# A fourth buffer for the keys' stacks, and another order of the transfers that fill the stacks

## The diff under test

The keys' stacks get a fourth buffer (`KB = 4`), the queries keep three. The room comes from `OT`, which has two slots in place of four, so that copy n waits for the transposes of the pair before it (`n // 2`). The staging room for routed weights, which lies over the keys' stacks, moves behind the first key buffer, and the row of ones that the keys' stacks get from memory is a third longer. In the loop the twelve transfers of a batch go out in another order: the three of the keys' high part come first, ahead of the wait for the earlier scores, which stands in `a_stack_q` for part 0; then queries high, keys middle, queries middle, queries low, keys low. The order in the prologue stays.

```diff
@@ -63,6 +63,7 @@
 PHASE_TILES = ((0, TA), (TA, NT))
 NV = 11
 XG, OB, QB, VB = NE, 4, 3, 4
+KB = QB + 1
 FIRST_B = (6, 6)
 FIRST = 5
 STAGE = 8
@@ -236,7 +237,7 @@
 
 
         half = QB * NH * S // 2
-        full = QB * (NH + NG) * S // 2
+        full = half + KB * NG * S // 2
         shapes = (("xt", (NT, H)), ("q32", (NQB, 2, QW)), ("qr", (NQB, 2, QW)), ("qp", (2, 3, S)), ("xn", (2, TB, H)),
                   ("xnT", (2, C, S)), ("PT", (2, 3 * 512)))
         area = sb("area", [P, full + sum(int(np.prod(d)) for _, d in shapes)])
@@ -251,7 +252,8 @@
         PTf = PT.rearrange("p a b -> p (a b)")
         qp = views["qp"].rearrange("p a b c -> p (a b c)").bitcast(BF16).rearrange(
             "p (r k i m q) -> p r k i m q", r=2, k=3, i=NQB, m=2)
-        stage = area[:, half:half + NQ * WE].rearrange("p (q n) -> p q n", q=NQ)
+        stage_at = full - QB * NG * S // 2
+        stage = area[:, stage_at:stage_at + NQ * WE].rearrange("p (q n) -> p q n", q=NQ)
         avg = area[:, 0:P]
         zeros = PTf[:, 4 * I:5 * I]
 
@@ -276,7 +278,7 @@
         kr = sb("kr", [NG * D, S])
         kp = JV[0:NG * D, 0:2 * 3 * S].rearrange("p (r k s) -> p r k s", r=2, k=3)
         Qs = area[:, 0:half].bitcast(BF16).rearrange("p (r h i n) -> p r h i n", r=QB, h=NH // 2, i=NQB)
-        Ks = area[:, half:full].bitcast(BF16).rearrange("p (r h s) -> p r h s", r=QB, h=NG)
+        Ks = area[:, half:full].bitcast(BF16).rearrange("p (r h s) -> p r h s", r=KB, h=NG)
         V = sb("V", [P, VB, TB, NG, 2 * D])
         mxa = sb("mxa", [P, 2, NH // 2, NQB])
         nmx = sb("nmx", [P, NH // 2, NQB], BF16)
@@ -284,7 +286,7 @@
         fin = sb("fin", [1, 2])
         hh = PTf[:, 4 * I:6 * I].rearrange("p (r i) -> p r i", r=2)
         J1 = PTf[:, 0:NT * NV * NSB // 2].bitcast(BF16).rearrange("p (t k j) -> p t k j", t=NT, k=NV)
-        OT = sb("OT", [P, 4, S])
+        OT = sb("OT", [P, 2, S])
         wide = xnrT[:].rearrange("p c s -> p (c s)")[:, 0:C * SLOTS * 32].rearrange("p (c q n) -> p c q n", c=C, q=SLOTS)
         turned = OT
         own = xnrT
@@ -1519,14 +1521,17 @@
             eng.wait_ge((a_qh, a_qm, a_ql)[part], 2 * b + 2)
             third = kp[:, b % 2, part]
             for k in [k for k, q in enumerate(K_PART) if q == part]:
-                eng.dma_start(Ks[k * D:k * D + D, r].rearrange("d g s -> d (g s)"), third).then_inc(
+                eng.dma_start(Ks[k * D:k * D + D, b % KB].rearrange("d g s -> d (g s)"), third).then_inc(
                     done or (a_qs[r] if b else a_qa), 16)
 
         def a_stack(sp, b):
 
-            for part in range(3):
-                a_stack_q(sp, b, part)
-                a_stack_k(sp, b, part)
+            a_stack_k(sp, b, 0)
+            a_stack_q(sp, b, 0)
+            a_stack_k(sp, b, 1)
+            a_stack_q(sp, b, 1)
+            a_stack_q(sp, b, 2)
+            a_stack_k(sp, b, 2)
 
         def stacks_written(b):
 
@@ -1559,7 +1564,7 @@
                 for i, at in (((3, 0),), ((2, 0),), ((1, 0), (0, 2 * QW)))[u]:
                     w = QW * (i + 1)
                     pe.matmul(o[:, 2 * P * h + at:2 * P * h + at + w], Qs[0:KROWS, r, 2 * g + h, i, :],
-                              Ks[0:KROWS, r, g, 0:w], start=(h == 0 and at == 0), stop=False)
+                              Ks[0:KROWS, b % KB, g, 0:w], start=(h == 0 and at == 0), stop=False)
             diagonal = (slice(3 * QW, 4 * QW), slice(2 * QW, 3 * QW), slice(QW, 3 * QW))[u]
             w = diagonal.stop - diagonal.start
             pe.matmul(o[:].rearrange("p (h k) -> p h k", h=2)[:, :, diagonal], identb,
@@ -1608,7 +1613,7 @@
             i0, k0 = ((0, 0), (2, 0), (2, P))[u]
             for h in range(2):
                 o = bank[u][:, h * S:(h + 1) * S].rearrange("p (m i q) -> p i m q", m=2, i=2)
-                last = pe.matmul(o, Ks[0:KROWS + 1, r, g, k0:k0 + P],
+                last = pe.matmul(o, Ks[0:KROWS + 1, b % KB, g, k0:k0 + P],
                                  Qs[0:KROWS + 1, r, 2 * g + h, i0:i0 + 2].rearrange("p i (m q) -> p i m q", m=2),
                                  start=True, stop=True)
             last.then_inc(a_st, 1)
@@ -1651,9 +1656,9 @@
         def a_values_copy(n):
             a = nc.scalar
             a.wait_ge(a_o, n + 1)
-            if n >= 4:
-                a.wait_ge(a_ot, n // 2 - 1)
-            a.copy(OT[:, n % 4, :], bank[5][:, (n % 2) * S:(n % 2) * S + S]).then_inc(a_os, 1)
+            if n >= 2:
+                a.wait_ge(a_ot, n // 2)
+            a.copy(OT[:, n % 2, :], bank[5][:, (n % 2) * S:(n % 2) * S + S]).then_inc(a_os, 1)
 
         def heads_bank(k):
 
@@ -1672,7 +1677,7 @@
             for i in range(TB):
                 for m in range(2):
                     at_ = (2 * i + m) * P
-                    last = pe.transpose(heads_bank(k)[:, at_:at_ + P], OT[:, (2 * k + m) % 4, i * P:(i + 1) * P], ident)
+                    last = pe.transpose(heads_bank(k)[:, at_:at_ + P], OT[:, m, i * P:(i + 1) * P], ident)
             last.then_inc(a_ot, 1)
 
 
@@ -2185,7 +2190,7 @@
         "wall": np.concatenate([a[n].reshape(NE, -1, P, a[n].shape[-1]).transpose(0, 2, 1, 3).reshape(NE * P, -1)
                                 for n in ("L0_ffn_gate_w", "L0_ffn_up_w", "L0_ffn_down_w")], 1),
         "constf": cf, "constb": cbf.astype(ml_dtypes.bfloat16),
-        "onerow": np.ones((1, QB * NG * S), ml_dtypes.bfloat16),
+        "onerow": np.ones((1, KB * NG * S), ml_dtypes.bfloat16),
     }
     nc = bacc.Bacc("TRN2", target_bir_lowering=False, num_devices=1)
     args = [nc.dram_tensor(n, v.shape, mybir.dt.from_np(v.dtype), kind="ExternalInput").ap()
```

## The computation

```python
x = x + 0.5 * ffn(layernorm(x))          # each token: its one expert, times its router probability
x = x + attention(layernorm(x))          # 16 heads of 16, four groups of keys and values, causal
x = x + 0.5 * ffn(layernorm(x))

# attention, per sequence: q of 16 heads, k and v of 4 groups, each shared by 4 heads
scores = einsum('bhqd,bhkd->bhqk', q, k) / sqrt(d)
attn = softmax(where(causal, -inf, scores))
out = einsum('bhqk,bhkd->bhqd', attn, v)
```

## Baseline

| what | value |
|---|---|
| time, median of 3 runs (lowest to highest) | 385.32 us (385.24 to 387.7) |
| profiled execution's own time | 385.73 us |
| its span | 384.0 us |
| TensorE matmuls busy | 353.8 us (92%) |
| VectorE busy | 227.4 us (59%) |
| ScalarE busy | 146.6 us (38%) |
| GpSimd busy | 172.8 us (45%) |
| mean granted TensorE clock | 0.976 |
| chain of work that ended last | TensorE 69%, VectorE 12%, DMA 7%, sync queue 6% |

### Profiler output for the unedited kernel

One profiled execution on the slowest core, in us unless ns is written; L12 is line 12 of the kernel. 1 busy time (PEld: TensorE's weight loads), 2 busy tenths in 40 slices (PEclk: granted clock), 3 DMA queues, 4 the chain that ended last, 5 costly groups with the idle time before them and its releaser, 6 DMA issues.

```text
span 384.0 us, 8412 instructions
## 1 busy us (share of the span) xinstructions
PE 353.8 (92%) x3157; PEld 285.8 (74%) x3157; DVE 227.4 (59%) x704; ACT 146.6 (38%) x310; POOL 172.8 (45%) x283
## 2 busy tenths in 40 slices
PE   8789999999999788889999999798899999999980
PEld 4459999999968446657776676565699999999660
DVE  4788955223222688687896878588658964223220
ACT  3312211211121156577876877478551212211210
POOL 2050532556221236487878757375604324661220
PEclk9979999999999999999999999899999999999995
DMA  8959960149801558413615325100401111598000
GB/s 262 411 178 394 328 237 30 55 127 353 342 27 44 162 142 111 86 45 81 113 30 124 77 57 117 36 13 28 125 2 43 42 38 61 157 329 330 29 26 13
DMA packets 28003, 50.01 MB, mean 130 GB/s; under 512 B 4812, under 2 KB 21584, under 8 KB 26930
## 3 DMA queue, kind: packets, MB, share of 16 engines
q1 hardware_dynamic: 20082, 24.89, 22.7%
q0 software_dynamic: 4656, 21.83, 16.4%
q10 hardware_dynamic: 3216, 2.67, 2.6%
HBM read 34.88 MB, written 6.82 MB: 109 GB/s over the span
## 4 chain that ended last, share of the span: by engine, by line
PE 69%; DVE 12%; DMA 7%; SPq 6%; issue 3%; ACT 1%; POOLq 0%; POOL 0%; DVEq 0%; ACTq 0%
PE bank L1136 29%; PE bank L1162 14%; SPq L1505 3%; PE bank L1561 3%; PE bank L579 3%; PE bank L1611 3%; DVE mxa L1578 2%; SPq L1522 2%; DMA area<-x2d 2%; DMA area<-JV 2%; PE bank L1096 2%; PE bank L1643 2%; PE bank L1124 2%; PE bank L1388 2%; DMA x2d<-area,sidx 1%
## 5 line engine op out<-in xcount | busy, mean ns | idle before, releaser
L1136 PEld LDWEIGHTS bank<-area,W 128*128 128x128 f32 x1024 | 119.0, 192 | 2.5 <-ACT area L1240 0.8
L1136 PE MATMUL bank<-area,W 128*128 128x128 f32 x1024 | 120.0, 276 | 0.3 <-ACT area L1240 0.2
L1321 DVE TENSOR_TENSOR area<-area,bank 128x512 f32<-128x512 f32 x34 | 23.4, 688 | 65.9 <-issue 46.2
L1621 ACT ACTIVATE area<-bank 128x512 f32<-128x512 f32 x96 | 54.6, 596 | 17.2 <-PE bank L1611 15.3
L1162 PE MATMUL bank<-W,area 128*128 128x256 f32 x256 | 60.9, 381 | 0.0
L1251 ACT ACTIVATE area<-bank 128x512 f32<-128x512 f32 x34 | 20.3, 597 | 97.5 <-PE bank L1136 91.0
L1578 DVE TENSOR_REDUCE mxa<-bank 128x2 f32<-128x512 f32 (+2 forms) x96 | 51.2, 552 | 9.3 <-PE bank L1565 9.0
L1630 POOL TENSOR_SCALAR_AFFINE_SELECT area<-area 128x512 f32<-128x512 f32 x64 | 41.4, 659 | 27.6 <-ACT area L1621 27.4
L1162 PEld LDWEIGHTS bank<-W,area 128*128 128x128 f32 x256 | 46.2, 190 | 5.7 <-issue 0.8
L978 POOL DMA_INDIRECT out<-area,sidx x17 | 17.0, 1003 | 57.5 <-DVE area L1306 55.3
L978 POOL DMA_INDIRECT x2d<-area,sidx x17 | 17.7, 1042 | 55.4 <-DVE area L1306 41.1
(11 more groups left out here) (218 smaller groups left out, 510.9 us busy)
## 6 DMA issues: line engine op xcount, KB each, us to landing
W<-wall SPq DMA_DIRECT2D x24, 512.0 KB, 6.7
area<-area SPq DMA_DIRECT2D x42, 128.0 KB, 3.8
area<-x SPq DMA_DIRECT2D x8, 256.0 KB, 5.3
area<-x2d SPq DMA_DIRECT2D x8, 256.0 KB, 5.6
rows<-area ACTq DMA_DIRECT2D x8, 256.0 KB, 2.6
area<-JV SPq DMA_DIRECT2D x40, 32.0 KB, 3.1
area<-area SPq DMA_DIRECT2D x12, 64.0 KB, 2.9
area<-x,gidx POOLq DMA_INDIRECT x18, 3.3
```

The costliest lines, as they stand in the source:

```text
L1136: last = pe.matmul(ps[:, i * P:(i + 1) * P], W[:, w:w + P], xT[:, j % 2, c, :], start=(c == 0), stop=(c == C - 1))
L1321: v.tensor_tensor(out, sil[:, n % 2, :], bank[2 + n % 2][:], ALU.mult).then_inc(f_h[l], 1)
L1621: a.activation(PT[:, n % 2, u * 512:(u + 1) * 512], bank[u][:], ACT.Exp, scale=D ** -0.5).then_inc(a_e, 1)
```

## Expected

The prediction took TensorE to bound the attention loop. 1.45 us of the long wait, 0.6 of two short ones and a clock loss of 1.7 at about one half made 2.9 us: 382.4 us, range 381.0 to 385.0.

## On the chip

The edit saved 0.54% of the run time.

| | before | after |
|---|---|---|
| time, median (lowest to highest) | 385.48 us (383.03 to 389.06) | 383.32 us (381.56 to 385.98) |
| profiled execution's own time | 385.73 us | 383.35 us |
| its span | 384.0 us | 381.6 us |
| ratio after to before | | 0.9946, 95% interval 0.9927 to 0.9965 |

The kernel became 0.54% faster, about 2.1 us (0.0054 x 385.48). The predicted 382.4 us lies 0.9 us under the measured median; the range holds it.

What follows compares the result with a forecast made beforehand.

Steps and rivals of the forecast that it cites:

- Where the kernel waits: Attention loop, last batch's stacks: TensorE idles 2.25 us until 242.27, time that the change can win back.
- The chain's start: Sync queue, last batch's twelve transfers: starts at 230.09 behind the row of maxima rather than 231.54, 1.45 us earlier.
- The wait would shrink by 1.45 us to 0.8: TensorE's wait for the last batch's stacks: 2.25 us falls by 1.45 to about 0.8 us.
- 0.6 us from the two short waits of earlier batches: Two earlier batches wait 0.29 and 0.33 us for the same transfers; the sum counts 0.6 us won.
- The clock at a chance of one half, 0.85 us of the sum: Behind the last batch's wait: clock 0.60 for 4.30 us costs 1.7 us, won back with a chance of about one half.
- No cost from the smaller buffer: Turned output's buffer: costs nothing, as the transposes it waits for stand ahead of the values on TensorE.
- The way to slower, queries held back until an earlier batch idles: Earlier batch: later queries make it idle and lose the clock, 0.4 and 1.7 us more, 387.4 us; slower by over 1%: 0.04.
- the sum of 2.9 us: Attention loop's total gain, expected at the kernel's end: long wait 1.45 us, short waits 0.6, clock 1.7 at about one half.

## Afterwards

### Why the prediction was right, and where a term was mis-sized

The main cause of the gain of 2.1 us (ratio 0.9946) is, by the medians, TensorE's clock behind the wait for the last batch's stacks. In the profile before, the clock falls there; in the profile after, where the wait is 0.46 us shorter (2.25 to 1.79 us), it stays up. Where the profiles of the kernels run here show the clock lost, the last values follow 30.05 to 30.09 us behind the end of that wait; where it is kept, 28.49 to 28.54, so losing it costs 1.55 us. The sum of the two, 2.01 us, is what an execution gains that would have lost the clock.

That the clock pays by itself is shown with no transfer moved. Thirteen filler matmuls (their output is not used) in place of five ahead of the wait, in the kernel before, kept the clock in the profile and gave a ratio of 0.9957. Taking four of the five fillers out of the kernel after brought the ratio back to 0.9981, and 5 of 12 executions, where it was 1 of 20, then had a mean clock of 0.973 or less. Among 49 executions of the kernel before, the 22 with such a mean took 386.8 us on average and the other 27 took 385.0. That the shorter wait is what keeps the clock is likely from these counts, but its length alone doesn't decide it, as the last section shows.

- **Where the kernel waits: right.** The prediction named the last batch's wait as the place where the loop can win, and the transfers' early start as the means. With the fourth buffer but the old order the ratio was 0.9999; with the new order but three buffers 1.0097. It takes both. The chain's start came 1.45 us earlier by the forecast and 1.39 in the profiles (231.54 - 229.60, less the 0.55 us by which TensorE's own work comes earlier there).
- **The wait would shrink by 1.45 us to 0.8: the term that was mis-sized.** It shrank by 0.46. The issue of the last transfer did move forward, by 1.34 us against TensorE's work, but the prediction let the landing move with it. The last transfer, 32 KB of keys, now stands behind three transfers of queries in a row, 128 KB each, and takes 3.48 us from issue to landing, where it took 2.59. With the keys' middle part put back between them it took 2.79, the wait was 1.11 us, and the ratio to before 0.9924 (interval 0.9899 to 0.9950).
- **0.6 us from the two short waits of earlier batches: not found.** Those two went, and one of 0.48 us (weight loads) came at batch 6 of 0 to 7, where the keys' transfers took 2.70 us to issue and held the queries back. The matmuls on the second step's values begin 0.53 us earlier in the profile after (167.56 before, 167.03 after), ahead of anything that the new order does, and those ahead of the last wait 0.55 (237.93 and 237.38): over 19 steps, almost nothing won.
- **The clock at a chance of one half, 0.85 us of the sum: too little by the medians.** Its price of 1.7 us was near the 1.55 measured. The thirteen fillers' 0.43% of 385 us is 1.7 us, about the whole price, though the interval (0.17% to 0.70%, 0.7 to 2.7 us) holds 0.85 too. By the mean clocks, the chance that the clock stays up after the change looks higher than a half: 1 of 20 executions has a mean clock of 0.973 or less, where 22 of 49 had before. The forecast took the clock before as always lost, and these means can't tell how often it was.
- **No cost from the smaller buffer: right.** ScalarE's copy into it waits 3.2 us in all, 16 times, each time for the values and not for the transposes.
- **The way to slower, queries held back until an earlier batch idles:** it did happen at batch 6, but small: 0.48 us, and the clock stayed up behind it. With the new order and three buffers, where the whole chain of transfers has to wait for the earlier scores, batches 3 and 5 wait 1.18 and 1.66 us.

That the sum of 2.9 us came near the measured 2.1 is in part luck, as two errors offset each other: 1.59 us too much from the long and the short waits (2.05 against 0.46), and about 0.7 too little from the clock (0.85 against 1.55).

What stays open is the exact share of the clock in the median of many executions. Only one profile of each kernel shows it directly, the mean clock of an execution also holds stretches outside the loop, and the interval of the run with thirteen fillers, 0.9930 to 0.9983, overlaps that of the change, 0.9927 to 0.9965. The clock as the larger part is the reading of the medians; these intervals don't force it.

### What to carry to other kernels

A wait of TensorE costs its length and, in some executions, a stretch at half clock behind it: price both, and look at the granted clock behind each wait, not only at the idle time. When transfers are issued earlier, ask what stands ahead of the last one: here putting large transfers right before a small one that ends the wait gave back 0.89 of the 1.34 us won at its issue. A new buffer pays only with the order of issue that uses it, and that order can cost without the buffer.

### What was not expected of the hardware

The length of one wait does not decide whether the clock falls. It fell from 2.4 to 1.2 GHz behind idle times of 1.62 and 1.87 us (both in the kernel before with nine fillers), 2.04 (fourth buffer, old order) and 2.25 us (the kernel before). It stayed at 2.4 behind 1.66 and 2.96 us (both with the new order and three buffers), 1.79 (the kernel after) and 2.59 us (the kernel after with one filler). In the profiles alone, a longer wait looks harmless and a shorter one harmful; the medians and mean clocks of many executions put that right. The Trainium skill (TensorE: Matmul & The Clock Gate, "What's actually happening") says that the monitor behind the clock runs free of the kernel, so that the moment of a change depends on where in its running the work falls. The idle times above don't contradict that, but no run here moved a wait of fixed length against it.

The sync engine needs about 0.6 us to issue each of these transfers, yet single issues took longer in most batches: three key transfers took 2.70 us in one batch of the kernel after and 1.87 in the next. Twelve issues in a row are thus a chain of 7.7 us (183.05 to 190.72, batch 4 of the kernel after) to 8.8 (229.60 to 238.35, the last). Before, the last was 8.7 us (231.54 to 240.23): the earlier start shifted the chain and did not shorten it.
